# Attention in another order: transposed scores ahead of two thirds of the weighted sums, normalising late in a slot, routing and splits moved

### What does this kernel compute?

```python
h = tokens(x)                                # shifted patches, layer norm, product with W: 16 image tokens of 192
h = concatenate([h, txt], axis=1)            # 16 sequences of 144 tokens
qkv = layernorm(h) @ w_attn + b_attn         # 12 heads of 16
w = softmax(einsum('bhsd,bhtd->bhst', q, k) / sqrt(16))
h = h + (w @ v) @ w_proj + b_proj
z = layernorm(h)
probs = softmax(z @ router_w.T)              # 8 experts
weights, sel = top_k(probs, 2)
h = h + sum over the two experts of weights * (gelu(z @ w1[e]) @ w2[e])
```

### What was edited?

No operation is added or taken away; calls stand in another order, and two waits change with them. On TensorE two of the three weighted sums go behind the transposed scores, the values of the even slot ahead of `post_rank`, and the chunk with c = 2 to the end of the even slot, where it waits for the routing positions (`dv_pos`). On ScalarE the splits of the chunk 2 and of the expert weights come at other places, and on VectorE the residuals come first in a slot, the normalising is in one piece late in it, and the last three parts of `route` and `post_pos` stand behind the block values.

```diff
--- before.py
+++ after.py
@@ -596,8 +596,9 @@
                     else:
                         pe.wait_ge(dv_st, k * 6)
                 elif c == 3:
-                    if counted(k - 1):
-                        pe.wait_ge(dv_h, k * 2 - 2) if not isinstance(k, int) or k > 1 else pe.wait_ge(dv_st, k * 6 + 2)
+                    pe.wait_ge(dv_h, k * 2 - 2) if not isinstance(k, int) or k > 1 else pe.wait_ge(dv_st, k * 6 + 2)
+                elif c == 2 and (not isinstance(k, int) or k > 2):
+                    pe.wait_ge(dv_pos, k - 2)
                 else:
                     pe.wait_ge(dv_st, k * 6 + (c - 1))
                 project(k, [c])
@@ -626,18 +627,18 @@
                 scores(n, 1, par, 0)
                 scores(n, 1, par, 1)
                 image_scores(n, 1, par)
+                if not last_:
+                    chunk(k + 1, 3)
+                minus_max(n, 1, 0)
                 weighted(n - 1, 0, 0)
-                minus_max(n, 1, 0)
-                weighted(n - 1, 0, 1)
                 scores_t(n, 1, par, 0)
                 minus_max(n, 1, 1)
+                if not last_:
+                    chunk(k + 1, 4)
+                scores_t(n, 1, par, 1)
+                image_scores_t(n, 1, par)
+                weighted(n - 1, 0, 1)
                 weighted(n - 1, 0, 2)
-                if not last_:
-                    chunk(k + 1, 3)
-                scores_t(n, 1, par, 1)
-                if not last_:
-                    chunk(k + 1, 4)
-                image_scores_t(n, 1, par)
                 if not last_:
                     chunk(k + 1, 5)
                 values(n, 1)
@@ -655,29 +656,30 @@
                     scores(n, 0, 1 - par, 0)
                     scores(n, 0, 1 - par, 1)
                     image_scores(n, 0, 1 - par)
-                weighted(n - 1, 1, 0)
                 if not first:
                     post_router(k - 1, 1)
                 if not last_:
                     minus_max(n, 0, 0)
-                weighted(n - 1, 1, 1)
+                weighted(n - 1, 1, 0)
                 if not last_:
                     scores_t(n, 0, 1 - par, 0)
                     minus_max(n, 0, 1)
-                weighted(n - 1, 1, 2)
-                if not last_:
                     chunk(k + 2, 0)
                     scores_t(n, 0, 1 - par, 1)
+                    image_scores_t(n, 0, 1 - par)
+                weighted(n - 1, 1, 1)
+                weighted(n - 1, 1, 2)
+                if not last_:
                     chunk(k + 2, 1)
-                    image_scores_t(n, 0, 1 - par)
-                    chunk(k + 2, 2)
+                    values(n, 0)
                 if not first:
-                    pe.wait_ge(dv_h, k * 2 + 1) if last_ else pe.wait_ge(dv_st, k * 6 + 15)
+                    pe.wait_ge(dv_h, k * 2 + 1) if last_ else pe.wait_ge(dv_st, k * 6 + 13)
                     post_rank(k - 1, 0)
                 if not last_:
-                    values(n, 0)
                     pe.wait_ge(dv_st, k * 6 + 14)
                 out_project(n - 1, 1, lambda j: ot[1][:, j, 0:TXT])
+                if not last_:
+                    chunk(k + 2, 2)
 
             attention(step, pe)
 
@@ -902,32 +904,33 @@
             exps(0, 0, 3)
             half(1, 1, 1)
             exps(0, 0, 4)
-            half(1, 1, 2)
 
             def step(act, k, par):
                 first, last_ = isinstance(k, int) and k == 0, isinstance(k, int) and k == STEPS - 1
                 n = k * 2 + 1
+                if not last_:
+                    half(k + 1, 1 - par, 2)
+                if not first:
+                    split_high(k - 1, 0)
+                if not last_:
+                    half(k + 1, 1 - par, 3)
                 aux(n, 1, 0)
                 exps(n, 1, 0)
                 aux(n, 1, 1)
                 exps(n, 1, 1)
                 if not last_:
-                    half(k + 1, 1 - par, 3)
+                    half(k + 1, 1 - par, 4)
                 exps(n, 1, 2)
                 exps(n, 1, 3)
-                if not last_:
-                    half(k + 1, 1 - par, 4)
                 exps(n, 1, 4)
                 if not last_:
                     half(k + 1, 1 - par, 5)
-                if not first:
-                    split_high(k - 1, 0)
-                    split_high(k - 1, 1)
                 image_sums(n - 1, 0)
                 value_rows(n, 1)
                 n = k * 2 + 2
                 if not first:
                     post_x2(k - 1, 1)
+                    split_high(k - 1, 1)
                 if not last_:
                     aux(n, 0, 0)
                     exps(n, 0, 0)
@@ -936,16 +939,15 @@
                     half(k + 2, par, 0)
                     exps(n, 0, 2)
                     exps(n, 0, 3)
+                    exps(n, 0, 4)
                     half(k + 2, par, 1)
-                    exps(n, 0, 4)
-                    half(k + 2, par, 2)
+                image_sums(n - 1, 1)
+                if not last_:
+                    value_rows(n, 0)
                 if not first:
                     post_exp(k - 1)
                     split_high(k - 1, 2)
                     split_high(k - 1, 3)
-                image_sums(n - 1, 1)
-                if not last_:
-                    value_rows(n, 0)
 
             attention(step, act)
             for n in range(3):
@@ -1225,28 +1227,29 @@
             low(1, 1, 0)
             block_values(0, 0)
             low(1, 1, 1)
-            low(1, 1, 2)
 
             def step(dve, k, par):
                 first, last_ = isinstance(k, int) and k == 0, isinstance(k, int) and k == STEPS - 1
                 n = k * 2 + 1
+                if not first:
+                    residual(n - 2, 1)
                 maxima(n, 1, 0)
                 maxima(n, 1, 1)
                 image_maxima(n, 1)
-                if not first:
-                    residual(n - 2, 1)
                 maxima(n, 1, 2)
                 maxima(n, 1, 3)
+                if not last_:
+                    low(k + 1, 1 - par, 2)
+                if not last_:
+                    low(k + 1, 1 - par, 3)
                 if not first:
                     post_stats(k - 1)
                 if not last_:
-                    low(k + 1, 1 - par, 3)
-                at = normalise(n - 1, 0, 0, None)
-                if not last_:
                     low(k + 1, 1 - par, 4)
-                at = normalise(n - 1, 0, 1, at)
                 if not first:
                     rows_at = post_rows(k - 1, 0, None)
+                at = normalise(n - 1, 0, 0, None)
+                at = normalise(n - 1, 0, 1, at)
                 at = normalise(n - 1, 0, 2, at)
                 if not last_:
                     low(k + 1, 1 - par, 5)
@@ -1257,20 +1260,16 @@
                 block_values(n, 1)
                 n = k * 2 + 2
                 r = None
+                residual(n - 2, 0)
                 if not last_:
                     maxima(n, 0, 0)
                     maxima(n, 0, 1)
                     image_maxima(n, 0)
-                if not first:
-                    r = route(k - 1, 0, r, 1)
-                residual(n - 2, 0)
-                if not first:
-                    r = route(k - 1, 1, r, 1)
-                if not last_:
                     maxima(n, 0, 2)
                     maxima(n, 0, 3)
                 if not first:
-                    r = route(k - 1, 2, r, 1)
+                    for part in range(3):
+                        r = route(k - 1, part, r, 1)
                 if not last_:
                     low(k + 2, par, 0)
                 if not first:
@@ -1278,22 +1277,17 @@
                 at = normalise(n - 1, 1, 0, None)
                 if not first:
                     r = route(k - 1, 4, r, 1)
+                at = normalise(n - 1, 1, 1, at)
+                at = normalise(n - 1, 1, 2, at)
                 if not last_:
                     low(k + 2, par, 1)
-                at = normalise(n - 1, 1, 1, at)
+                normalise(n - 1, 1, 3, at)
+                if not last_:
+                    block_values(n, 0)
                 if not first:
-                    r = route(k - 1, 5, r, 1)
-                if not last_:
-                    low(k + 2, par, 2)
-                at = normalise(n - 1, 1, 2, at)
-                if not first:
-                    r = route(k - 1, 6, r, 1)
-                normalise(n - 1, 1, 3, at)
-                if not first:
-                    r = route(k - 1, 7, r, 1)
+                    for part in range(5, 8):
+                        r = route(k - 1, part, r, 1)
                     post_pos(k - 1, 0)
-                if not last_:
-                    block_values(n, 0)
 
             link.per = 40
             attention(step, dve, link)
```

More of the change, by code:

```diff
@@ L628, in step @@
                 image_scores(n, 1, par)
+                if not last_:
+                    chunk(k + 1, 3)
+                minus_max(n, 1, 0)
```

(40 more changed lines are left out.)

### What does the profiler show before the change?

One profiled execution on the slowest core, in us unless ns is written; L12 is line 12 of the kernel. 1 busy time (PEld: TensorE's weight loads), 2 busy tenths in 40 slices (PEclk: granted clock), 3 DMA queues, 4 the chain that ended last, 5 costly groups with the idle time before them and its releaser, 6 DMA issues.

```text
span 516.1 us, 14007 instructions
## 1 busy us (share of the span) xinstructions
PE 394.4 (76%) x4748; PEld 298.6 (58%) x4749; DVE 289.0 (56%) x842; ACT 214.2 (42%) x455; POOL 205.4 (40%) x283
## 2 busy tenths in 40 slices
PE   2595658877777987878787651199998989989982
PEld 1353425555555655555555441189797988979761
DVE  5695753356675667666766768544443444434430
ACT  1312844345555354535455522054543444444330
POOL 0692300001454536363453575304443344434342
PEclk9698667598999799979899965599999999999987
DMA  8803000000141404131312243503433333333322
GB/s 256 305 11 91 1 1 1 1 2 3 32 125 33 123 30 123 30 123 30 97 41 79 92 138 131 182 3 48 63 55 56 50 59 55 60 53 53 47 33 23
DMA packets 29091, 35.33 MB, mean 68 GB/s; under 512 B 3557, under 2 KB 25254, under 8 KB 29058
## 3 DMA queue, kind: packets, MB, share of 16 engines
q1 hardware_dynamic: 20130, 25.93, 16.7%
q0 software_dynamic: 8352, 8.14, 10.5%
q10 hardware_dynamic: 576, 0.80, 0.4%
HBM read 22.96 MB, written 11.91 MB: 68 GB/s over the span
## 4 chain that ended last, share of the span: by engine, by line
PE 60%; DVE 15%; issue 9%; DMA 6%; ACT 4%; POOL 3%; DVEq 0%; POOLq 0%; SPq 0%; ACTq 0%
PE bank L724 14%; PE bank L739 13%; PE bank L453 5%; PE bank L494 4%; PE bank L515 4%; PE bank L537 4%; PE bank L525 3%; PE bank L527 2%; PE bank L397 2%; DMA routed_rows<-area 2%; DVE area L1088 2%; POOL routed_rows L1526 2%; DVE bst L1003 2%; DVE area L1119 2%; PE bank L711 2%
## 5 line engine op out<-in xcount | busy, mean ns | idle before, releaser
L1581 POOL DMA_INDIRECT out<-area x46 | 71.2, 1547 | 111.2 <-DVE area L1408 93.6
L724 PE MATMUL bank<-area,w1s 128*128 128x256 f16 (+1 forms) x750 | 85.7, 271 | 8.8 <-issue 8.0
L974 ACT ACTIVATE area<-bank 128x512 f16<-128x512 f32 (+1 forms) x75 | 42.2, 563 | 104.9 <-PE bank L724 104.8
L724 PEld LDWEIGHTS bank<-area,w1s 128*128 x750 | 69.7, 100 | 21.5 <-issue 10.8
L739 PE MATMUL bank<-w2s,area 128*128 x828 | 74.5, 248 | 0.6 <-DVE area L1408 0.6
L1390 DVE TENSOR_TENSOR area<-area 128x512 f16<-128x512 f32 (+1 forms) x75 | 46.3, 643 | 47.1 <-ACT area L975 47.0
L739 PEld LDWEIGHTS bank<-w2s,area 128*128 128x128 f16 x828 | 66.2, 98 | 4.7 <-issue 1.3
L1511 POOL COPY area<-xt 128x128 f16 (+1 forms) x48 | 12.2, 295 | 89.6 <-PE bank L515 89.5
L453 PE MATMUL bank<-xt,wqk 128*128 (+1 forms) x255 | 44.3, 309 | 1.1 <-DVE xt L1068 1.1
L1088 DVE TENSOR_REDUCE area<-bank 128x3 f16<-128x432 f32 x64 | 35.6, 599 | 14.0 <-PE bank L463 14.0
L1526 POOL DMA_INDIRECT routed_rows<-area x36 | 35.6, 988 | 19.8 <-DVE area L1205 11.3
(11 more groups left out here) (201 smaller groups left out, 715.0 us busy)
## 6 DMA issues: line engine op xcount, KB each, us to landing
stage<-a_w SPq DMA_DIRECT2D x16, 384.0 KB, 5.1
stage<-a_w SPq DMA_DIRECT2D x24, 192.0 KB, 2.5
area<-routed_rows SPq DMA_DIRECT2D x21, 196.0 KB, 2.4
w2s<-a_tok_w SPq DMA_DIRECT2D x3, 810.0 KB
h<-a_txt SPq DMA_DIRECT2D x2, 768.0 KB, 12.6
out<-h SPq DMA_DIRECT2D x8, 192.0 KB
routed_rows<-area SPq DMA_DIRECT2D x5, 196.0 KB, 4.5
w1s<-a_halo SPq DMA_DIRECT2D x1, 972.0 KB, 4.6
```

The costliest lines, as they stand in the source:

```text
L724: last = mm(o, w, xe[q][:, t, 0:rows], start=n == 0, stop=n == 4)
L974: actf(chunks_of(gh[q], b, rows), src, ACT.Gelu_apprx_tanh)
L1581: g.indirect_dma_start(out[:, :], bass.IndirectOffsetOnAxis(ap=xr[p][:, h, ROW_ID:ROW_ID + 1].bitcast(U32), axis=0), yb[p][:, h, :], None, ...
```

### How fast was the old version?

| what | before |
| --- | --- |
| median of 3 runs | 519.3 us (517.43 to 520.68) |
| profiled execution, its span | 517.99 us, 516.1 us |
| busy over the span: PE, DVE, ACT, POOL | 394.4, 289.0, 214.2, 205.4 us |
| granted TensorE clock, mean of the span | 0.883 of full speed |
| from 190 to 220 us: PE, DVE, ACT busy; clock | 24.26, 20.13, 16.85 us of 30; 1.00 |
| from 220 to 250 us: PE, DVE, ACT busy; clock | 23.48, 19.24, 15.63 us of 30; 0.89 |

### What did the forecast say?

The prediction took a dependency chain through all engines, from normalising multiply to next normalising, as the bound. A loss of 2.9 us a step, 17 over six full steps, gave 536 us, 8 times in 10 between 514 and 548.

### Did it help?

Run time went up by 12.1%.

The kernel became slower: 583.2 us (580.18 to 590.88) against 519.3 us, a ratio of 1.121 with a 95% interval of 1.114 to 1.128. The profiled execution has a span of 578.3 us, 62.2 us more than before. The number of matmuls is the same, 4748, but TensorE needs 439.9 us for them instead of 394.4.

The account below looks back on a forecast made before the run.

Parts of the forecast that it names:

- something that might give a little back: TensorE's clock over the whole loop: perhaps little of the 17 us loss returned by it, without a size of its own.
- the price of the late weighted sums and the late normalising: In each step, normalising starts later with less in its midst: 0.3 us won in even slot, 0.2 lost in odd.
- the tail of the even slot: From normalising multiply to next scores: chunk waits for routing positions, scores at 5.2 us instead of 2.2, 3.0 later.
- the forecast of 5.2: Multiply's end to next scores: values 1.2, copy 0.5, block values 0.4, routing 0.4, gate and positions 2.0, chunk 0.8 us.
- new idle time ahead of the maxima: TensorE ahead of the first maxima: about a microsecond of idle time, since a weighted sum no longer fills it.
- the sum of 2.9 us a step: Each middle attention step: scores 3.0 us later, 0.3 won and 0.2 lost by normalising; 17 us over six full steps.

Follow-up runs that it names:

- early splits: Kernel before with only the splits of w1 on ScalarE moved early, the first to the beginning of the odd slot: 524.4 us, 1.3% more.

### Why was the prediction wrong?

The prediction was 536 us, and the kernel took 583.2. It had the side right and forecast a quarter of the loss.

**The main cause is TensorE's clock, which the prediction named only as something that might give a little back.** Of the 62.2 us by which the span grew, 45.5 are TensorE's busy time, 439.9 against 394.4 us for the same 4748 matmuls; its idle time grew by 16.7 (138.4 against 121.7, span less busy time). From 100 to 300 us the granted clock is 0.69 instead of 0.94; the chip gives two levels, 2.4 and 1.2 GHz, and a projection chunk's matmul at its median takes 397 ns instead of 286. With idle matmuls of 128 rows in the gaps of the changed kernel, the clock there rose to 0.93 and the time fell to 554.3 us, though work was added.

**The step that failed** is the price of the late weighted sums and the late normalising, 0.3 us won in an even slot and 0.2 lost in an odd one, together with the remark that the clock would return a little. The prediction took TensorE's durations from a stretch at full clock and set the order of TensorE's work down as free. It isn't: the kernel before with only the second and third weighted sums put behind the transposed scores, in the even slot ahead of a chunk too, and the normalising late, took 551.4 us against 517.9, and 21.6 of the 29.4 us in its profiled execution are TensorE's busy time.

**How it goes on.** TensorE at half its clock in the changed kernel, timeline of one even slot (start, duration, instruction):

```profile
206.21 0.42 PE L494 MATMUL bank<-area 32*128 32x144 f16 x4
...
210.27 0.42 PE L504 MATMUL bank<-area 32*32 32x144 f16 x8
...
211.47 0.85 PE L525 MATMUL bank<-area 128*128 128x144 f32 x2
...
214.31 1.38 PE L453 MATMUL bank<-xt,wqk 128*128 x5
```

Here TensorE works from 206.21 to 215.69 without a wait, and the clock, which fell at 206.2 while TensorE was at work (its last wait, of 0.72 us, had ended at 205.10), doesn't rise (length, busy time of TensorE, its weight loads, VectorE, ScalarE and GpSimd, the granted clock, then DMA share and GB/s):

```profile
206.21:215.69 9.48, 9.48 (x109) 5.71 (x105) 2.49 (x15) 3.43 (x7) 0.29 (x1) 0.50 0.04 12
```

It rises only at 226.7, in the second of two chunks with the scores between them, after a wait of 1.84 us:

```profile
223.48 1.38 PE L453 MATMUL bank<-xt,wqk 128*128 x5 [1.84 <-DVE area L1207]
224.79 0.56 PE L463 MATMUL bank<-area 32*128 32x144 f16 x12
...
225.75 1.22 PE L453 MATMUL bank<-xt,wqk 128*128 x5
...
227.35 0.51 PE L525 MATMUL bank<-area 128*128 128x144 f32 x2
```

The weighted sum takes 0.51 us for its first two matmuls at full clock and 0.85 at half. Before the change, a sum or a chunk stood ahead of each of the three groups of transposed scores, which read 32 rows; now the third, the image's, follows the second directly, one chunk is left between the first and the second, and two of the sums come behind all three. In the kernel before the stretches at half clock from 100 to 275 us are four, of 3.5 to 7 us; in the changed kernel, from 100 to 325 us, there are seven of 3 to 7 us and five of 13.5 to 31 (read in windows of half a microsecond). That it is this order of sums, chunks and transposed scores that holds the clock down is a reading of the listing and not shown: the late sums cost the clock when tried alone, but no run moved one group of matmuls by itself. The Trainium skill, page "TensorE: Matmul & The Clock Gate", section "What's actually happening", says that the throttled state is the default "and activity releases the throttle". The filled gaps agree (0.69 to 0.93). But being busy in the profile was not enough, as the stretch above shows: and filled with the same number of matmuls over the same columns that read only 32 rows, the changed kernel took 566.3 to 604.0 us, against 580.2 to 590.9 without a filler and 545.5 to 561.2 with 128 rows.

**What was right is that the tail of the even slot costs, and nearly by how much at one level of the clock.** The prediction held that the chunk behind the positions, these behind the block values, and those behind the values, would put the next scores 5.2 us behind the multiply instead of 2.2 (its terms as written add up to 5.3) and cost about 3 us a step, 17 in all. The kernel before with this part alone took 541.2 us against 518.9, 22.3 more. By the profiles 13.0 of 21.0 us are TensorE's busy time (407.4 against 394.4), a loss of clock that the sum doesn't hold, so that 17 comes near 22.3 is in part luck. From the multiply to the scores it was 7.5 us at half clock in the step shown, against 3.9 at half clock in the kernel before: about 3.5 longer at one level. What the forecast of 5.2 misses in it is the values, 1.8 us instead of 1.0, and the chunk, 1.4 instead of 0.8, both at half clock, and the gate and positions, 2.95 us instead of 2.0, since a multiplication among them took 1.66 us beside a subtraction on GpSimd. TensorE waited 11.5 us for the positions in the changed kernel, 1.84 in the step shown; but the kernel before had waited 9.1 us ahead of the routing's rank products, for the split of the chunk that the change moved, and that wait is gone. The prediction has no term for it. The slow multiplication mattered little: with that subtraction cut to 8 columns the wait fell to 0.8 us in all and the time only to 578.2.

**The tail isn't needed for the loss.** With it put back, and all the rest of the change left, the kernel took 586.4 us at a clock of 0.67 from 100 to 300 us; with matmuls of 128 rows in its gaps it took 556.7 at 0.83. The parts don't add up to it: by the spans of the profiled executions tail 21.0, late sums 29.4 and early splits 4.3 us make 54.7 of the 62.2, and yet the whole without its tail loses as much. What the early chunk 3, the first weighted sum behind the maxima and the early residuals do by themselves was not measured, nor the changed kernel with only the late sums put back, nor which of TensorE's matmuls count how much for its clock.

**The new idle time ahead of the maxima** was forecast at about a microsecond, but has no term in the sum of 2.9 us a step. In the even slot shown it is 0.87 us instead of 0.26; in all, these waits grew only from 7.0 to 9.6 us.

### What carries over to other kernels?

A new order of the same matmuls is not free at the clock: before prices are taken from a stretch at full clock, give the chance that the clock falls a price of its own, from rows at half clock. When a kernel gets slower, compare TensorE's busy time for the same count of matmuls first: here it was 45.5 of 62.2 us, and taking away 10.7 us of the waits for the routing positions, which the trace named, gave back 5. A few idle matmuls of 128 rows in the gaps were a cheap test of it.

### What did the runs show of the hardware that was not expected?

- TensorE worked 9.5 us without a wait at half its clock in the changed kernel (206.21 to 215.69). Idle matmuls of 128 rows in its gaps took the median from 583.2 to 554.3 us, of 32 rows to 578.7.
- Executions of one and the same kernel can lie 6.7% apart, and the clock goes with them: four with the 32-row filler took 566.3 to 604.0 us at clocks of the whole span from 0.831 to 0.748.
- A VectorE multiplication of 128x32 with both inputs in SBUF took 1.66 us while GpSimd subtracted 128x768 beside it, and 0.22 when that subtraction had 8 columns. It started at 220.84, 0.03 behind GpSimd's, and ended at 222.50; GpSimd's two subtractions take 2.50 us together, the first of them, the 128x768, 1.64, to 222.45. The Trainium skill, page "SBUF — State Buffer", section "SBUF: two separate sides", says that the two engines share a pair of ports as an exclusive lock, which a VectorE operation with two SBUF inputs needs beside a GpSimd operation that reads SBUF, and which GpSimd, if it starts first, holds for its whole instruction. The trace agrees: the multiplication ended 0.05 us behind the subtraction.
